# One graph layer on one core: the order of the sync engine's stores, weight loads and first index loads before the gathers

## The diff under test

In SP's program the second set of weights (load_w(1)) is loaded after the fourth half batch's store, ahead of the wait for the control result, and no longer after the eighth. The wait for `most` and the index loads of the first two tiles come after the sixth half batch's store, and no longer after the eighth; half batches seven to thirteen follow. In DVE's last_group control_most comes after the low part of tile 25 (DVE_LOW + 5), and no longer after that of tile 33 (DVE_NORM + 2).

```diff
             for first, stop in halves_[:4]:
                 store_table(first, stop)
+            load_w(1)
             sp.wait_ge(s_ctlchain, CTL_CHAIN)
             sp.dma_start(ctl_d, ctl_i[0:TILES, :]).then_inc(s_ctlo, 16)
             sp.wait_ge(s_ctlo, 16)
             sp.dma_start(control[:, :, :], ctl_d.rearrange("(o t) c -> o t c", o=1)).then_inc(s_ctl, 16)
-            for first, stop in halves_[4:8]:
+            for first, stop in halves_[4:6]:
                 store_table(first, stop)
-            load_w(1)
             sp.wait_ge(s_most, 1)
             extra = sp.value_load(most[0:1, 0:1], min_val=0, max_val=MAX_EXTRA)
             with sp.If(extra < 1):
                 for tile in range(2):
                     indices(tile, 0, tile)
-            for first, stop in halves_[8:]:
+            for first, stop in halves_[6:]:
                 store_table(first, stop)
...
                     table_low(tile)
-                    if tile == DVE_NORM + 2:
+                    if tile == DVE_LOW + 5:
                         control_most()
```

## The program it belongs to

```python
xn = _layernorm(x)
agg = segment_sum(xn[src], dst, 6250)          # sum of the neighbours' rows
h = relu(((1 + eps) * xn + agg) @ W1 + b1)
gnn = h @ W2 + b2
mix = linear_attention(xn, wq, wk, wv) @ wo + bo   # needs sum over all nodes of k^T v first
x = x + gnn + mix
x = x + moe(_layernorm(x))                     # 8 experts, top 2
```

## The kernel as it stood

| what | value |
|---|---|
| median of 3 runs | 1266.93 us (1266.42 to 1269.2) |
| profiled execution's own time | 1274.84 us |
| its span in the profile | 1273.0 us |
| mean granted clock of PE | 0.97 |
| PE busy | 1148.3 us (90%) |
| POOL busy | 865.6 us (68%) |
| DVE busy | 962.4 us (76%) |
| ACT busy | 689.6 us (54%) |

### Its profile

The page is one execution under the profiler, slowest core; times in us unless marked ns, Lnnn a source line. Parts: engine busy times, 40 slices in busy tenths (PEclk is TensorE's granted clock), DMA queues, the critical chain, the costliest instruction groups (busy, mean ns, idle before and its releaser), DMA issues.

```text
span 1273.0 us, 27398 instructions
## 1 busy us (share of the span) xinstructions
PE 1148.3 (90%) x8398; PEld 1018.6 (80%) x8398; DVE 962.4 (76%) x3372; ACT 689.6 (54%) x1445; POOL 865.6 (68%) x928
## 2 busy tenths in 40 slices
PE   0089996899999999999999998999999999999998
PEld 0067775789988888899889887898999888888997
DVE  7956666787888678778887777777878887777772
ACT  2856554454665455465654564546555654554662
POOL 3357777777777777777777777777777777777200
PEclk9989998899999999899999999999999999998995
DMA  9486655444444444444444444444444444444100
GB/s 284 138 274 190 192 151 144 121 133 125 135 133 130 125 135 123 129 133 131 132 129 140 129 131 121 131 131 121 139 122 139 141 122 137 124 129 124 53 12 12
DMA packets 110050, 170.02 MB, mean 134 GB/s; under 512 B 31482, under 2 KB 81400, under 8 KB 109943
## 3 DMA queue, kind: packets, MB, share of 16 engines
q0 software_dynamic: 42400, 115.71, 31.3%
q10 hardware_dynamic: 32240, 30.37, 7.7%
q1 hardware_dynamic: 35302, 22.70, 5.9%
HBM read 149.51 MB, written 19.20 MB: 133 GB/s over the span
## 4 chain that ended last, share of the span: by engine, by line
POOL 53%; issue 19%; PE 18%; DVE 4%; DMA 2%; SPq 1%; POOLq 1%; ACT 0%; ACTq 0%; DVEq 0%
POOL ring L692 53%; PE bank L1021 6%; PE bank L1034 6%; PE bank L988 2%; PE bank L955 2%; DMA lx<-in_x 1%; DVE lstat L1327 1%; PE bank L998 1%; DVE onehot L1407 1%; DMA table_scratch<-ring 0%; PE bank L1047 0%; DMA ring<-table_scratch,idx_stage 0%; PE bank L975 0%; DVE lx L1349 0%; POOLq L718 0%
## 5 line engine op out<-in xcount | busy, mean ns | idle before, releaser
L692 POOL DMA_INDIRECT ring<-table_scratch,idx_stage x882 | 844.7, 958 | 297.7 <-issue 296.2
L1034 PE MATMUL bank<-we,wkv 128*128 128x256 f32 (+1 forms) x2352 | 329.9, 293 | 0.0
L1021 PE MATMUL bank<-tokT,we 128*128 128x256 f32 (+1 forms) x2400 | 325.0, 288 | 0.3
L1034 PEld LDWEIGHTS bank<-we,wkv 128*128 128x128 f32 (+1 forms) x2352 | 307.4, 197 | 7.8 <-issue 1.4
L1021 PEld LDWEIGHTS bank<-tokT,we 128*128 128x128 f32 x2400 | 300.6, 192 | 11.2 <-issue 7.9
L835 ACT ACTIVATE bank<-bank,be 128x256 f32<-128x256 f32 (+1 forms) x400 | 159.6, 439 | 167.5 <-PE bank L1021 167.1
L955 PE MATMUL bank<-ring,onehot 128*128 128x512 f16 x882 | 221.9, 391 | 24.2 <-DMA ring<-table_scratch,idx_stage 21.9
L1512 DVE SCALAR_TENSOR_TENSOR area<-bank,comb,area 128x256 f32<-128x256 f32 (+1 forms) x392 | 168.8, 471 | 30.8 <-PE bank L1034 28.3
L1407 DVE TENSOR_SCALAR onehot<-iota_h,dst_rel 128x128 f16<-128x128 f16 x882 | 160.3, 281 | 4.9
L955 PEld LDWEIGHTS bank<-ring,onehot 128*128 128x128 f16 x882 | 78.7, 99 | 106.0 <-issue 17.6
L842 ACT ACTIVATE wkv<-bank 128x512 fp32r<-128x512 f32 (+1 forms) x200 | 117.1, 585 | 54.6 <-PE bank L1034 51.2
(11 more groups left out here) (156 smaller groups left out, 1479.9 us busy)
## 6 DMA issues: line engine op xcount, KB each, us to landing
ring<-table_scratch,idx_stage POOLq DMA_INDIRECT x882
area<-xn_scratch ACTq DMA_DIRECT2D x48, 256.0 KB
table_scratch<-ring SPq DMA_DIRECT2D x12, 512.0 KB, 3.8
xn_scratch<-lx SPq DMA_DIRECT2D x6, 1024.0 KB, 6.1
area<-in_x ACTq DMA_DIRECT2D x24, 256.0 KB
out<-area ACTq DMA_DIRECT2D x24, 256.0 KB
lx<-in_x SPq DMA_DIRECT2D x5, 1024.0 KB, 13.4
stage_w<-in_we ACTq DMA_DIRECT2D x16, 256.0 KB, 3.5
```

The source lines that it names most:

```text
L692: pool.indirect_dma_start(out=ring[:, u, j, :].bitcast(F32), out_offset=None, in_=table_d.bitcast(F32), in_offset=bass.IndirectOffsetOnAxi ...
L1021: last = pe.matmul(tokens(halves(bank_), s)[:, half], weight[:, wp, k, half * P:(half + 1) * P], tokens(act_parts[:, ap], s)[:, k], start= ...
L1034: last = pe.matmul(halves(bank_)[0:r, t, :], act_parts[:, ap, k, t * P:t * P + r], weight[:, wp, k, :], start=n == 0, stop=n == len(pairs) ...
```

## Timing with the edit

The edit hardly moved the run time (-0.3%).

| what | before | after |
|---|---|---|
| median | 1267.76 us (20 runs, 1262.21 to 1269.34) | 1263.61 us (20 runs, 1259.14 to 1268.29) |
| ratio to before | | 0.997, 95% interval 0.9959 to 0.9981 |
| the profiled execution's own time, its span | 1274.84, 1273.0 us | 1263.66, 1261.8 us |
| mean granted clock of PE | 0.97 | 0.979 |

The ratio is a gain of 3.8 us, with 2.4 to 5.2 us as its interval (0.0019 and 0.0041 of 1267.76); the two medians themselves are 4.15 us apart. The spans of the two profiled executions are 11.2 us apart.

What follows compares the result with a forecast made beforehand. The prediction took the gathers to bound the kernel, their start waiting for the last table store. With s_table 4.9 us earlier, 1266.9 - 4.9 = 1262.0 us, range 1258.5 to 1265.3.

Steps and rivals of the forecast that it cites:

- the start waits for the last table store: First gather on POOL, 73.18 us before, waits for the last table store; SP's stores were held by `most` and index loads until 62.44.
- half batches then go out as they come: SP's stores: seventh and eighth ready when SP returns at about 57.2 us, the others follow, thirteenth issued at about 62.3.
- the last lands in 4 to 5 us: Last table store's landing estimated at 4 to 5 us, against 6.30 before; s_table at about 67 us, 4.9 us earlier.
- The forecast put `most` at 51.6 us and 5.6 us between it and the next store: control_most after tile 25's low part gives `most` at about 51.6 us; 5.6 us later SP is back, by about 57.2.
- ACT's stall goes and PE keeps up: ACT's 4.62 us idle for the third weight load all but goes; PE's mix stage moves forward nearly as far as the gathers.
- The way to the other side: Earlier weight load delays the control result by 2 us or more, DVE and last stores slip, about 1268 us; slower 0.05.
- The predicted 4.9: s_table 4.9 us earlier, taken off the whole kernel's time: 1266.9 - 4.9 = 1262.0 us.
- The loss that was named as likely: Gain partly lost because PE in the main loop hasn't 5 us of slack; called more likely than the slower outcome.

## Looking back

### Why the prediction was right

The prediction was 1262.0 us (1258.5 to 1265.3) for what came out at 1263.61 us, and a gain of 4.9 us for one of 3.8 us (interval 2.4 to 5.2).

**Main cause, shown.** The changed kernel is 3.8 us faster because its first gather (an indirect load of table rows, issued by POOL) starts 4.58 us earlier (68.60 us, not 73.18). POOL then issues 882 gathers, one every 1.26 us, with no wait over 0.3 us, and PE ends 74 to 87 us behind the last of them. In six kernels with the start at different places the time went with it. The times are ratios with intervals of 0.1 to 0.3% to either side, so entries under some 2.5 us apart are not told from each other:

| kernel | first gather, us | against before | last gather, us | time against before |
|---|---|---|---|---|
| whole change | 68.60 | -4.58 | 1183.07 | 0.997, -3.8 us |
| the second weight load put back ahead of the wait for `most` | 69.02 | -4.16 | 1182.61 | 0.997, -3.8 us |
| before | 73.18 | 0 | 1185.63 | 1 |
| whole change, gathers held back by 13 memsets | 73.48 | +0.30 | 1185.64 | 1.0006, +0.8 us |
| before, third weight load early | 73.86 | +0.68 | 1184.99 | 1.0017, +2.1 us |
| whole change, gathers held back by 40 memsets | 83.77 | +10.59 | 1198.18 | 1.0093, +11.8 us |

**That the start waits for the last table store, held up by SP's wait for `most` (a value that DVE reduces and SP reads) and the index loads: right.** SP came back to its stores at 55.23 us (57.2 was forecast) and not at 62.44. With control_most (DVE's reduction to `most`) alone moved on DVE the start stayed at 73.01 us, and with the second weight load alone moved it was 72.73 us; with control_most, SP's wait and the index loads moved it was 69.02 us. So it takes the early value and the early place in SP's program.

**That half batches then go out as they come, and the last lands in 4 to 5 us: the right end, partly by luck.** The stores did go out as DVE finished their low parts: SP, once back, waited for DVE six times (6.1 us in all), and the last store was issued at 61.85 us (62.3 forecast). But its landing took about 5.4 us, longer than the 4 to 5 estimated: the third weight load, issued right behind the landing of all stores (s_table), starts at 68.06 us, where before it started 0.78 us behind the 71.85 us at which the last store had landed. The DMA view shows why. From about 56.3 to 64.4 us the DMA engines wrote six half batches at about 385 GB/s without a break, 1.36 us each, as fast as DVE made them; behind that block the last, short store ran at 46 to 50 GB/s for 2.5 us. These two errors cancel to 0.3 us: s_table came about 4.6 us earlier, 4.9 were forecast.

A third error hid what the two would have shown. The forecast put `most` at 51.6 us and 5.6 us between it and the next store; it came at 50.95 us and took 4.28 us, since 1.1 of the 5.6 us were weight issues that the change had moved away. So SP was back 2 us sooner than forecast. By the forecast's own steps that was worth nothing, but a block of 8.1 us that begins 2 us later ends 2 us later: with SP back at 57.2 us the block would have ended at about 66.4 us, and the start would have won about 2.6 us and not 4.58. That is an estimate, from the 8.1 us of the block; that the start follows SP's return is seen where the second weight load was put back ahead of the wait for `most` (back 0.43 us later, first gather 0.42 us later).

**That ACT's stall goes and PE keeps up: right, and it is a condition, not a gain.** The stall went, the granted clock from 78 to 90 us was 1.00 and not 0.79, and PE reached its first sum of gathered rows 6.3 us earlier. But with the stall alone taken away from the kernel before, PE was 4.4 us earlier there and the kernel was 1.0017 of before, no faster. And with the gathers alone held back by 4.9 us in the changed kernel, 4.2 us of PE's lead stayed and the gain was gone. With the gathers held back by 15.2 us PE was at its first sum 6.6 us earlier than before, and waited 5.09 us for rows between its first sums.

**The way to the other side, that the weight load delays the control result: didn't happen.** The control result was sent at 44.92 us (45.27 before) and `most` was reduced at 50.95 us.

**From 4.6 us at the start to 3.8 us at the end.** The predicted 4.9 took the start's gain for the end's. The interval of 2.4 to 5.2 us holds 4.6 as well, so it isn't shown that anything was lost. In the profiled pair the last gather starts only 2.56 us earlier: the stretch from the first to the last gather was 1112.45 us before and 1114.47 after. In the six kernels of the table it is 1114.47, 1113.59, 1112.45, 1112.16, 1111.13 and 1114.41 us, in the table's order: the shorter the later the start, but for the longest hold. Whether an earlier start costs some 2 us on the way, or single executions vary by as much, stays open. The loss that was named as likely, PE in the main loop without 5 us of slack, isn't seen: POOL waited for PE no longer than the usual 0.3 us between two gathers.

**The 11.2 us between the two profiled spans.** The last gather is 2.6 us earlier; the other 8.6 us lie behind it, where PE finishes alone. The windows view of PE (window, its us, busy us, granted clock, DMA share, GB/s), kernel before:

```profile
1230.00:1240.00 10.00, 10.00 (x89) 1.00 0.01 2
1240.00:1250.00 10.00, 9.18 (x54) 0.68 0.08 26
1250.00:1260.00 10.00, 10.00 (x50) 0.50 0.01 2
1260.00:1275.00 15.00, 7.71 (x37) 0.61 0.03 8
```

changed kernel:

```profile
1230.00:1240.00 10.00, 9.19 (x75) 0.94 0.00 1
1240.00:1250.00 10.00, 10.00 (x54) 0.55 0.08 28
1250.00:1260.00 10.00, 6.26 (x53) 0.96 0.03 8
```

and the kernel before with the third weight load early:

```profile
1230.00:1240.00 10.00, 9.19 (x80) 1.00 0.01 2
1240.00:1250.00 10.00, 10.00 (x91) 1.00 0.08 28
1250.00:1260.00 10.00, 3.48 (x28) 0.77 0.04 12
```

Before was granted 1.2 GHz (0.50) for most of its last 30 us, the changed kernel for most of 1240 to 1250 us, the third not before 1250 us, 9 us from its end; a full 10 us held 50, 54 and 91 matmuls. From the last gather to the end took 87.4, 78.7 and 74.0 us. PE's program is the same in all three, and the third, slower than before by its median, has the shorter profiled span (1259.0 us, not 1273.0). So the profiled execution says when the gathers start, and only many executions say what that is worth.

### What to carry to other kernels

Find the engine that never pauses from some point to the end, and look for what releases its first instruction: moving that release by 4.2 to 15 us moved the end by about as much here, within the noise, while 4.4 us won on the busiest engine (PE, 90% busy) were worth nothing. In a queue's program, a wait for a small result from another engine holds back all that stands behind it; place it where the result is just ready, with as little as possible finished work behind it, and bring the result forward too. The earlier result alone moved the start by under 0.2 us. Judge gains of this size by medians of many executions; read from the profile only the interval that the change acts on.

### What the runs showed of the hardware

- A small store can be the slowest of a queue. The last table store writes 106 rows of 1 KB; in both kernels it is seen as about 2.5 us at a DMA share of 0.1 (about two of 16 engines) and 46 to 50 GB/s, behind half batches of 128 partitions that went at 385 GB/s. The Trainium skill, page "DMA: Bandwidth & Descriptors", section "Why a DMA increments its semaphore by 16 and not by 1", says that a transfer is spread over the largest number of engines up to 16 that divides the outer sizes; worked out from that rule, an estimate, 106 rows go over 2. The trace agrees, with its share of 0.1. Splitting that store wasn't tried.
- The end of a kernel's last stretch can be granted either clock with the same program: from 1240 to 1250 us the mean was 0.68, 0.55 and 1.00 in three profiles, and the last gather was followed by 87.4, 78.7 and 74.0 us. The times of one kernel spread over 7 to 9 us (1262.21 to 1269.34 and 1259.14 to 1268.29 us in 20 runs each), and the clock goes with them: of 26 executions of the kernel before on one chip, the four with a mean granted clock of 0.98 or more were the four fastest (1260.07 to 1261.83 us). How much of the spread comes from the last stretch isn't shown.
- A stall of 4.3 us of PE at 73.4 us was followed by a granted clock of 0.69, 0.50 and 0.67 in the three stretches of 3 us from 75 to 84 us, where the changed kernel had 1.00 throughout. It made no difference to the end: with the third weight load early PE had no such stall and 1.00 up to 84 us, and the time was 1.0017 of before.
- POOL's row of a gather is mostly 0.95 us (some 40 of the 882 take 1.0 to 1.5) and the next begins 0.30 us later, at a busy share of the DMA engines of 0.9 (78 to 90 us) as at 0.45 (200 to 1100 us). The Trainium skill, page "Perfetto Trace Analysis", section "Summary: the profiler window per engine type", says that such a row ends when the descriptors are made and not when the data have moved; the trace agrees, in that PE still waits for gathered rows (23.4 us in all in the changed kernel) while POOL waits for nothing.
